# New block orders on five engines in a transformer's attention and feed-forward pipeline

### What is the reference?

```python
for i in range(6):
    x = attn_layer(shift_tokens(x), Wqkv[i], q_scale[i], k_scale[i], Wo[i]) + x   # 16 heads of 64, windows of 32
    x = ffn_layer(shift_tokens(x), ln_g[i], ln_b[i], W1[i], b1[i], W2[i], b2[i]) + x
# attn_layer: q, k = l2norm(...) * scale, rotary; softmax(8 q k^T, masked) v; @ Wo
# ffn_layer: LayerNorm; a, gate = split(xn @ W1 + b1); a * gelu(gate) @ W2 + b2
```

### What was edited?

No block is changed. Only the order in which each engine calls its blocks, and the step (lag) in which some run, are changed, in the loop and in the drain.

- TensorE: `k_turn` is called first in the step, for the unit whose `k_turn` was last in the step before, so it keeps its place in the sequence. `gate` moves behind `v_project`. `mask_in` moves from ahead of the scores to between `q_turn` and `weighted`. `p_turn` moves between `q_project` and `k_project`. `x_turn` moves behind `ffn_out`.
- ScalarE: `gelu` goes to the head of the next step, with the weight cast `w_high_part` behind it, now two units later. `p_copy` moves between the two squares, `exp_set` behind them, and `o_copy` ahead of `xn_copy`.
- VectorE: `hidden` is called first. `q_rotate` comes ahead of `ffn_add`, `subtract` directly ahead of `hidden`, and Newton's step ahead of `attention_add`.
- GpSimd: `q_sine` goes ahead of `low_and_tables` and `x_low`. The other blocks keep their sequence, with their lags one lower.
- The drain has a new order on all four engines, and ScalarE's has one `gelu_set` and two `exp_set` fewer at its end.

The step functions of the diff (GpSimd, ScalarE, VectorE, TensorE), and ScalarE's drain:

```diff
                     def step(at):
-                        run(k_normal, at(2))
                         run(low_and_tables, at(0))
-                        run(x_low, first_half(at(0)))
-                        run(q_sine, at(1))
-                        run(p_normal, at(3))
-                        run(q_normal, at(1))
-                        run(k_sine, at(1))
+                        run(x_low, first_half(at(-1)))
+                        run(p_normal, at(2))
+                        run(q_normal, at(0))
+                        run(k_sine, at(0))
+                        run(k_normal, at(0))
+                        run(q_sine, at(-1))
                     pipeline(step, -1, N_UNITS)
...
                     def step(at):
+                        run(gelu, tile(at(8)))
+                        run(w_high_part, at(1))
                         run(k_halo, at(1))
+                        run(q_square, at(0))
+                        run(p_copy, at(3))
+                        run(k_square, at(0))
                         run(exp_set, tile(at(8)))
-                        run(q_square, at(0))
-                        run(k_square, at(0))
+                        run(q_copy, at(1))
                         run(exponent, at(2))
                         run(x_high, first_half(at(-1)))
-                        run(q_copy, at(1))
+                        run(o_copy, at(4))
                         run(xn_copy, tile(at(7)))
-                        run(p_copy, at(3))
-                        run(o_copy, at(4))
                         run(k_copy, at(1))
                         run(qk_root, at(0))
                         run(gelu_set, tile(at(7)))
                         run(v_copy, at(0))
                         run(ffn_root, tile(at(6)))
-                        run(gelu, tile(at(7)))
-                        run(w_high_part, at(-1))
...
-                    k_halo(unit(61)); o_copy(unit(58)); exponent(unit(60)); q_copy(unit(61)); xn_copy(unit(55))
-                    p_copy(unit(59)); own_exponent(0); k_copy(unit(61)); gelu_set(unit(55)); gelu(unit(55))
-                    exp_set(unit(55)); p_copy(unit(60)); o_copy(unit(59)); exponent(unit(61)); own_exponent(1)
-                    own_p_copy(0); ffn_root(unit(57)); o_copy(unit(60)); own_exponent(2); own_p_copy(1); xn_copy(unit(57))
-                    p_copy(unit(61)); own_exponent(3); gelu_set(unit(57)); gelu(unit(57)); exp_set(unit(57)); own_p_copy(2)
-                    ffn_root(unit(59)); o_copy(unit(61)); own_exponent(4); xn_copy(unit(59)); own_p_copy(3)
-                    ffn_root(unit(61)); gelu_set(unit(59)); gelu(unit(59)); exp_set(unit(59)); xn_copy(unit(61))
-                    own_p_copy(4); gelu_set(unit(61)); gelu(unit(61)); exp_set(unit(61))
+                    o_copy(unit(58)); k_halo(unit(61)); xn_copy(unit(55)); p_copy(unit(59)); exponent(unit(60))
+                    q_copy(unit(61)); own_exponent(0); gelu_set(unit(55)); k_copy(unit(61)); gelu(unit(55))
+                    exp_set(unit(55)); p_copy(unit(60)); exponent(unit(61)); o_copy(unit(59)); own_exponent(1)
+                    own_p_copy(0); ffn_root(unit(57)); o_copy(unit(60)); p_copy(unit(61)); own_exponent(2)
+                    gelu_set(unit(57)); xn_copy(unit(57)); own_p_copy(1); gelu(unit(57)); exp_set(unit(57))
+                    own_exponent(3); own_p_copy(2); ffn_root(unit(59)); own_exponent(4); o_copy(unit(61))
+                    xn_copy(unit(59)); own_p_copy(3); ffn_root(unit(61)); gelu_set(unit(59)); gelu(unit(59))
+                    xn_copy(unit(61)); own_p_copy(4); gelu(unit(61))
...
                     def step(at):
-                        run(subtract, at(2))
+                        run(hidden, tile(at(8)))
+                        run(q_rotate, at(0))
                         run(ffn_add, tile(at(8)))
+                        run(ffn_moments, tile(at(6)))
+                        run(squares, at(0))
                         run(ffn_aggregate, tile(at(6)))
-                        run(q_rotate, at(0))
-                        run(squares, at(0))
                         run(denominators, at(2))
                         run(guard, at(0))
                         run(ffn_variance, tile(at(6)))
                         run(reciprocals, at(2))
                         run(k_rotate, at(0))
+                        newton(at(0), tile(at(6)))
                         run(attention_add, tile(at(5)))
-                        newton(at(0), tile(at(6)))
                         run(maximum, at(1))
                         run(ffn_normal, tile(at(6)))
-                        run(hidden, tile(at(7)))
-                        run(ffn_moments, tile(at(5)))
+                        run(subtract, at(1))
...
                     def step(at):
+                        run(k_turn, at(2))
+                        run(v_project, at(1))
                         run(gate, tile(at(8)))
-                        run(mask_in, at(2))
-                        run(v_project, at(1))
                         run(scores, at(2))
                         run(value, tile(at(8)))
-                        run(x_turn, tile(at(6)))
                         run(q_project, at(0))
+                        run(p_turn, at(3))
                         run(k_project, at(0))
                         run(ffn_out, tile(at(8)))
-                        run(p_turn, at(3))
+                        run(x_turn, tile(at(6)))
                         run(xn_turn, tile(at(7)))
                         run(q_turn, at(1))
+                        run(mask_in, at(1))
                         run(weighted, at(4))
                         run(project_out, at(5))
-                        run(k_turn, at(1))
```

More of the change, by code:

```diff
@@ L1133, in step @@
                     def step(at):
-                        run(k_normal, at(2))
                         run(low_and_tables, at(0))
-                        run(x_low, first_half(at(0)))
-                        run(q_sine, at(1))
-                        run(p_normal, at(3))
-                        run(q_normal, at(1))
-                        run(k_sine, at(1))
+                        run(x_low, first_half(at(-1)))
[4 more added lines that the diff above has]
+                        run(q_sine, at(-1))
                     pipeline(step, -1, N_UNITS)
-                    k_normal(unit(60)); q_sine(unit(61)); p_normal(unit(59)); k_sine(unit(61)); q_normal(unit(61))
-                    k_normal(unit(61)); p_normal(unit(60)); own_normal(0); own_normal(1); p_normal(unit(61)); own_normal(2)
-                    own_normal(3); own_normal(4)
+                    p_normal(unit(60)); own_normal(0); p_normal(unit(61)); own_normal(1); own_normal(2); own_normal(3)
+                    own_normal(4)
                 @block.scalar
@@ L1510, in step @@
                         run(k_rotate, at(0))
+                        newton(at(0), tile(at(6)))
                         run(attention_add, tile(at(5)))
-                        newton(at(0), tile(at(6)))
                         run(maximum, at(1))
                         run(ffn_normal, tile(at(6)))
-                        run(hidden, tile(at(7)))
-                        run(ffn_moments, tile(at(5)))
+                        run(subtract, at(1))
                     pipeline(step, -1, N_UNITS)
-                    subtract(unit(60)); own_maximum(0); own_subtract(0); denominators(unit(60)); reciprocals(unit(60))
@@ L1520, in _ @@
[L1520 to L1529, removed]
@@ L1530, in _ @@
-                    ffn_normal(unit(61)); hidden(unit(59)); own_add(3); fin_add_x(2); ffn_add(unit(59)); fin_add_x(3)
-                    hidden(unit(61)); own_add(4); ffn_add(unit(61)); fin_add_x(4)
+                    own_maximum(0); own_subtract(0); denominators(unit(60)); attention_add(unit(57)); own_denominators(0)
+                    reciprocals(unit(60)); own_reciprocals(0); own_maximum(1); hidden(unit(55)); maximum(unit(61))
+                    subtract(unit(61)); ffn_moments(unit(57)); own_subtract(1); denominators(unit(61))
@@ new lines, in _ @@
+                    ffn_aggregate(unit(57)); reciprocals(unit(61)); own_denominators(1); own_reciprocals(1)
+                    ffn_variance(unit(57)); ffn_add(unit(55)); own_maximum(2); own_add(0); own_subtract(2)
+                    newton(None, unit(57)); ffn_normal(unit(57)); own_maximum(3); own_subtract(3); own_denominators(2)
+                    attention_add(unit(59)); own_reciprocals(2); own_maximum(4); own_add(1); hidden(unit(57))
+                    own_denominators(3); ffn_moments(unit(59)); ffn_aggregate(unit(59)); own_reciprocals(3)
@@ new lines, in _ @@
+                    ffn_variance(unit(59)); own_subtract(4); ffn_add(unit(57)); newton(None, unit(59)); own_denominators(4)
+                    ffn_normal(unit(59)); own_add(2); attention_add(unit(61)); fin_add_x(0); ffn_moments(unit(61))
+                    ffn_aggregate(unit(61)); fin_add_x(1); ffn_variance(unit(61)); own_reciprocals(4)
```

(15 more changed lines are left out.)

### What did one profiled run look like?

One profiled execution on the slowest core, in us unless ns is written; L12 is line 12 of the kernel. 1 busy time (PEld: TensorE's weight loads), 2 busy tenths in 40 slices (PEclk: granted clock), 3 DMA queues, 4 the chain that ended last, 5 costly groups with the idle time before them and its releaser, 6 DMA issues.

```text
span 673.8 us, 27001 instructions; the slowest of 8 cores (669.9 to 673.8 us)
## 1 busy us (share of the span) xinstructions
PE 627.5 (93%) x10297; PEld 523.9 (78%) x10297; DVE 586.0 (87%) x1486; ACT 549.2 (82%) x1170; POOL 465.9 (69%) x467
## 2 busy tenths in 40 slices
PE   3799998779999999999999999999999999999897
PEld 1467697467888888888888888888888888888686
DVE  5757275899999999999999999999999999999984
ACT  2614543677989999999999999999999999999766
POOL 2494001799977888888888888888888877777421
PEclk9969999999999999999999999999999999999999
DMA  7540001242343322443225332253322422222200
GB/s 184 72 133 2 3 4 41 75 110 65 110 113 96 96 66 64 110 145 96 65 65 144 111 95 65 65 152 103 96 65 66 127 65 65 66 65 69 60 6 16
DMA packets 42351, 54.20 MB, mean 80 GB/s; under 512 B 13044, under 2 KB 19954, under 8 KB 42226
## 3 DMA queue, kind: packets, MB, share of 16 engines
q1 hardware_dynamic: 42226, 52.50, 29.1%
HBM read 19.64 MB, written 0.33 MB: 30 GB/s over the span
## 4 chain that ended last, share of the span: by engine, by line
PE 55%; ACT 13%; issue 7%; DVE 2%; POOL 1%; ACTq 0%; DVEq 0%; POOLq 0%
PE psum L1670 7%; PE psum L1657 7%; PE psum L1579 6%; PE psum L1547 5%; PE psum L1538 5%; PE psum L1540 4%; PE psum L1539 4%; PE psum L1640 3%; PE psum L1554 3%; PE psum L1629 3%; ACT pT L1223 2%; PE psum L1617 2%; ACT L1161 2%; ACT ge L1153 2%; PE psum L1710 1%
## 5 line engine op out<-in xcount | busy, mean ns | idle before, releaser
L1076 POOL TENSOR_TENSOR qkn<-rc,r 128x512 f32<-128x512 f32 x62 | 64.7, 1044 | 45.2 <-DVE r L1461 45.2
L1538 PE MATMUL psum<-wqkv_hi,xs_hi 128*128 128x512 f32 x186 | 90.7, 488 | 2.8 <-POOL xs_lo L1118 1.4
L1110 POOL TENSOR_TENSOR rc<-rc,rs 128x512 f32<-128x512 f32 x62 | 79.3, 1280 | 11.2 <-DVE rs L1337 11.2
L1337 DVE TENSOR_TENSOR rc<-psum,tab 128x512 f32<-128x512 f32 x124 | 83.1, 670 | 3.7 <-ACT sq L1186 2.8
L1337 DVE TENSOR_TENSOR rs<-psum,tab 128x512 f32<-128x512 f32 x124 | 84.3, 680 | 0.0
L1579 PEld LDWEIGHTS psum<-kb,qb 64*32 64x32 f32 x3968 | 58.4, 107 | 27.5 <-issue 27.5
L1082 POOL TENSOR_TENSOR rc<-rc,rs 128x512 f32<-128x512 f32 x62 | 79.5, 1283 | 0.1
L1124 POOL TENSOR_TENSOR e<-e,rden 128x512 f32<-128x512 f32 x62 | 64.7, 1044 | 21.5 <-DVE rden L1428 21.5
L1407 DVE TENSOR_REDUCE ss<-sq 128x16 f32<-128x1024 f32 x62 | 75.0, 1209 | 0.0
L1540 PE MATMUL psum<-wqkv_hi,xs_lo 128*128 128x512 f32 x186 | 74.2, 399 | 0.0
L1539 PE MATMUL psum<-wqkv_lo,xs_hi 128*128 128x512 f32 x186 | 73.4, 395 | 0.0
(11 more groups left out here) (213 smaller groups left out, 1697.7 us busy)
## 6 DMA issues: line engine op xcount, KB each, us to landing
v<-vtok SPq DMA_DIRECT2D x186, 128.0 KB, 2.4
stage<-in_L_ffn_Wqkv SPq DMA_DIRECT2D x36, 256.0 KB, 3.9
v<-vtok SPq DMA_DIRECT2D x124, 64.0 KB, 2.0
wo_sb<-in_L_ffn_Wo SPq DMA_DIRECT2D x6, 512.0 KB, 6.2
w_sb<-in_L_ffn_W SPq DMA_DIRECT2D x6, 341.0 KB, 5.0
xtok<-in_hidden SPq DMA_DIRECT2D x1, 768.0 KB, 7.7
consts<-in_constants SPq DMA_DIRECT2D x1, 768.0 KB, 12.9
w_sb<-in_L_ffn_W SPq DMA_DIRECT2D x6, 128.0 KB
```

Of the source, the lines that this page charges most:

```text
L1110: nc.gpsimd.tensor_tensor(whole, whole, rs[:, u.half, 0, :, :, :].rearrange("p h f d -> p (h f d)"), ALU.add)\
L1337: last = nc.vector.tensor_tensor(out, by_head, tab[:, u.layer % 2, i, u.t:u.t + 1, :].rearrange("p t (f d) -> p t f d", f=2) .broadcast_to ...
L1538: nc.tensor.matmul(out_bank, xs_hi[:, u.slot, :], wqkv_hi[:, lb, c], start=True, stop=False)
```

### How long did it take before?

| what | us |
|---|---|
| time, median of 3 executions (676.69 to 677.97) | 676.83 |
| the profiled execution's own time | 675.62 |
| its span, slowest core | 673.8 |
| busy in the span: TensorE (PE) | 627.5 (93%) |
| VectorE (DVE) | 586.0 (87%) |
| ScalarE (ACT) | 549.2 (82%) |
| GpSimd (POOL) | 465.9 (69%) |

### Faster or slower?

New time over old: 1.0054, so slower.

| | before | after |
|---|---|---|
| time, median, us | 676.76 (675.45 to 677.97, 6 executions) | 680.68 (679.21 to 681.17, 6 executions) |
| ratio after to before, 95% interval | | 1.0054 [1.0038, 1.0069] |
| span of the slowest core, us | 673.8 | 679.0 |

The change made the kernel slower by 0.54%, about 3.9 us by the medians.

A forecast was written before the change was run, and what follows sets the result against it. Three nearly full engines, TensorE leading and ScalarE close behind, were taken to bound the loop. From 676.8 us, 3.5 us for the loop and 1.5 us for the drain gave 671.8, predicted as 672 us, range 661 to 681 us.

The forecast's parts named there:

- It can only close gaps: Whole loop: the change removes no work there, so its only possible effect is to close gaps between blocks.
- the 3.5 us that it took for TensorE's gain in the loop: TensorE in the loop: half of about 7 us of its own idle time would be regained, 3.5 us.
- less TensorE work lies between k's transposes and the scores: TensorE in the loop: with the mask moved away, less work lies ahead of the scores that wait for k's copy.
- the strongest way to the other side: Loop: p_copy's delay and the exposed k's copy cost 0.1 us in 62 units, 6 us, about 683 us; slower 0.30.
- 0.38 us of the scores for k's copy: Loop, one tile of 16.69 us: the scores wait 0.38 us for ScalarE's copy of k, showing ScalarE close behind TensorE.
- p_copy between the two squares is harmful: ScalarE in the loop: p_copy there delays k's square and everything behind it; part of the 6 us loss argument.
- hb's wait for gelu and the stream addition's wait for the second feed-forward product: VectorE in the loop: these two waits, 4.9 + 5.0 = 9.9 us in 300 us, should go.
- most of it isn't on the path: VectorE's two waits in the loop: most of their 9.9 us saves no kernel time because TensorE is the fuller engine.
- the tiles in which ScalarE is fullest get little shorter: ScalarE in the loop: it keeps its blocks between gelu and k's copy, so its fullest tile shortens little; no size given.
- 1.34 us of idle time in 100 us: TensorE in the loop: this idle time is what it can gain, about 7 us over some 500 us.
- 1.5 us of gain: Drain, TensorE idle 5.7 of 34 us: the new order and omitted table loads should return about 1.5 us.

### Why was the prediction wrong?

**The sign.** The prediction was 672 us, with faster as the likeliest outcome; the kernel took 680.68 us, 0.54% more. The step that failed is "It can only close gaps", and the 3.5 us that it took for TensorE's gain in the loop. In the traces the loop lost 7.2 us in place of that gain. That the measured time still lies at the upper end of the range given, 661 to 681 us, is no merit of the reasoning. A new order removes no work, but it can open gaps as well as close them.

**The main cause.** It is the mask's matmul, moved from between k's transposes and the scores to between q's transposes and the weighted values. With that move alone, in the kernel before, the time rose to 684.19 us (ratio 1.0099, interval 1.0080 to 1.0118), and 25 tiles of the loop from 413.8 to 420.4 us. With the mask alone put back in the changed kernel the time fell to 677.47 us, and the same 25 tiles from 420.8 to 416.9 us. The mechanism shows in the timeline. Between k's transposes and the scores ScalarE must copy k, which takes 0.59 us, and the scores start 1.44 us behind k's transposes, before and after, with the mask between them or without it (1.43 us with the mask alone moved). There the mask cost TensorE no time, in the units in which no feed-forward product runs between the two. In its new place it costs 0.22 us in every unit: the weighted values start 0.75 us behind q's transposes, not 0.53. It stands there ahead of k's transposes, in the chain q's transposes, mask, weighted values, output projection, k's transposes, k's copy, scores, so that all that follows comes later. The units with a feed-forward product ahead of the scores give their 0.22 us back. The others don't, wherever no weight cast delays ScalarE: there the scores start 0.20 us later behind v's last matmul. With the mask alone moved, 10.8 us came in at its new place over 25 tiles and 8.2 us were given back at the old one. A further 4.1 us stand in the steps of the second feed-forward product. There the waits for gelu's result and for hidden's grew, which ScalarE's later copies explain, though no run shows this link by itself.

**The term was seen and not priced.** The prediction said that with the mask moved away less TensorE work lies between k's transposes and the scores, and it named a loss in each unit, 6 us in all, as the strongest way to the other side. That was the right mechanism, and 0.1 us in each unit is as much as the 0.20 us that was found in every second one. But it stood beside the sum and not in it. The wait that it had at hand, 0.38 us of the scores for k's copy, doesn't give the price: it stands in a tile with a weight cast, where ScalarE was behind, and after the change it is gone. The tiles without a cast, in which nothing waited, have the price. In one of the last layer k's copy ended 0.16 us ahead of the scores (571.83 and 571.99 us in the trace of before), and at the same place after the change, where the scores do wait for it, it ended 0.14 us ahead of them. So TensorE could do without 0.02 us of work there, and the mask held 0.22 us. The other half of that argument, that p_copy between the two squares is harmful, isn't borne out: with p_copy put back, and p's transposes left in their new place, the kernel took 695.9 us, 2.8% more than before.

**VectorE's waits.** That hb's wait for gelu and the stream addition's wait for the second feed-forward product would go was right: 4.9 and 5.0 us in 300 us became 0.0 and 1.2. That most of it isn't on the path was right as well. But VectorE's new order had a cost that wasn't seen: subtract, 0.69 us, now runs directly ahead of hidden, and TensorE waited for hidden's result for 5.1 us in 25 tiles, against 1.5. With subtract alone put back behind hidden the kernel took 679.68 us, and 25 tiles 1.7 us less. So waits of VectorE disappeared, and TensorE, the fullest engine, got one.

**ScalarE and TensorE.** That the tiles in which ScalarE is fullest get little shorter was right as far as it went. In a middle layer, tiles of 16.17 to 17.12 us became tiles of 16.6 to 16.97 us, more even and longer on average (82.97 against 84.30 us for five).

**TensorE's idle share as the size of the prize.** The prediction took the 1.34 us of idle time in 100 us as the possible gain. This share doesn't measure it: TensorE was busy for 98.66 us of the same 100 us before and 98.34 after, although the tile became 1.6% longer. The modelled ends of the matmuls cover stalls of 0.1 to 0.2 us, and only the time between starts shows them.

**The drain.** It was forecast at 1.5 us of gain and gave 3.5 us (54.53 to 51.03 us from the last start of k's transposes in the loop to the end). With the new drain alone the kernel took 673.97 us (ratio 0.9948, interval 0.9911 to 0.9984), and the trace shows 2.9 us less in the drain. The direction was right and the size too small. The three waits of TensorE ahead of the second feed-forward product, 0.56, 1.03 and 0.72 us, are gone. This gain is why the change as a whole cost 3.9 us and not 7.

**What stays open.** With the mask and subtract both put back the kernel took 675.99 us, and 2.0 of the 7.0 us in the 25 tiles remained, in the fifth layer and in the last. In the last layer they are a wait of the scores for k's copy, which ScalarE's new order lets start 0.95 us behind k's transposes, not 0.69 us. Which of ScalarE's moves does this wasn't tried. Nor is it shown what the new places of p_copy and of p's transposes are worth as a pair, or what the table loads left out of the drain gave.

### What carries over to other kernels?

When a block moves in a fixed order, price both of its places. Work that stands between a producer and the wait for another engine's answer can be free there, and the same work in front of the producer is paid in full, as a delay of all that follows. Where three engines are over 90% busy, as here, moving one block of 0.22 us can cost 1% of the kernel, and putting two blocks right may bring less than the sum. To judge a nearly full TensorE, compare the times between the starts of its blocks. Count from a block that the change leaves in its place. And test the loop and the drain apart, since a gain in one can hide a loss in the other.

### What was unexpected of the hardware?

The loop repeats very exactly. The 25 tiles differ by 0.2 us of 414 us between the eight cores of the kernel before (by 0.7 us at most in the kernels of the experiments), and the kernel with the same loop and a new drain took 413.76 us for them in another execution, against 413.78. So a difference of 0.02 us per tile can be read from one trace, while the timed ratios have intervals some ten times as wide.

A block of small matmuls starts later behind a large one than another large block does. The start of the scores lies 0.33 us behind v's last matmul where nothing holds it up, and the start of another 128x512 matmul 0.23 us. The bf16 mask matmul adds 0.22 us to the distance between starts in its old place (0.44 us from its start to the second matmul of v, against 0.23 us from one matmul to the next) and in its new one (0.75 us against 0.53 from q's transposes to the weighted values), although the trace shows it busy for 0.38 us.
